# A relational graph network with attention and experts: the loads at the start and the order of the last block are changed

**Trace summary.** One profiled execution on the slowest core, in us unless ns is written; L12 is line 12 of the kernel. 1 busy time (PEld: TensorE's weight loads), 2 busy tenths in 40 slices (PEclk: granted clock), 3 DMA queues, 4 the chain that ended last, 5 costly groups with the idle time before them and its releaser, 6 DMA issues.

```text
span 6531.2 us, 82572 instructions
## 1 busy us (share of the span) xinstructions
PE 5414.8 (83%) x22990; PEld 4056.3 (62%) x22990; DVE 2018.7 (31%) x5385; ACT 1063.2 (16%) x2755; POOL 4629.2 (71%) x4909
## 2 busy tenths in 40 slices
PE   8977777777777778888888888887888888888888
PEld 3445555555555546666666666665777777777776
DVE  3321211121221223232323333333444444444444
ACT  2211111111111111111111111111222222222222
POOL 1057777777777767777777777776777777777775
PEclk9988888888888889999999999999999999999999
DMA  6654444444444444555445444445333334333433
GB/s 194 180 154 137 137 137 136 137 137 137 137 137 137 137 143 145 147 145 146 146 148 149 147 145 147 146 146 149 115 115 115 116 115 115 115 116 115 115 115 90
DMA packets 354283, 887.87 MB, mean 136 GB/s; under 512 B 86138, under 2 KB 179198, under 8 KB 335527
## 3 DMA queue, kind: packets, MB, share of 16 engines
q0 software_dynamic: 232080, 633.91, 33.1%
q10 hardware_dynamic: 114472, 243.54, 12.8%
q1 hardware_dynamic: 7350, 5.61, 0.3%
HBM read 697.11 MB, written 185.60 MB: 135 GB/s over the span
## 4 chain that ended last, share of the span: by engine, by line
POOL 48%; PE 27%; issue 16%; DMA 4%; ACTq 3%; ACT 1%; POOLq 1%; DVE 0%; DVEq 0%; SPq 0%
POOL ring L497 48%; PE ps_out L1381 10%; PE ps_y L1347 7%; DMA ring<-table,gather_idx 3%; PE ps_tr L1548 2%; PE ps_b L1536 1%; PE ps_c L1347 1%; PE ps_b L1347 1%; PE ps_c L1536 1%; PE ps_y L1634 1%; ACTq L609 1%; ACTq L730 1%; ACT y_stage L513 1%; ACTq L689 1%; ACTq L690 0%
## 5 line engine op out<-in xcount | busy, mean ns | idle before, releaser
L497 POOL DMA_INDIRECT ring<-table,gather_idx x4836 | 4584.5, 948 | 1517.8 <-issue 1487.1
L1381 PE MATMUL ps_out<-ring,onehot 128*125 x8400 | 2250.9, 421 | 708.8 <-SPq L424 670.2
L1381 PEld LDWEIGHTS ps_out<-ring,onehot 128*125 128x125 f32 x8400 | 1704.4, 210 | 1134.6 <-issue 858.8
L1347 PE MATMUL ps_y<-W,hT 128*125 128x512 f32 (+1 forms) x2400 | 1016.2, 563 | 0.9 <-ACT hT L560 0.9
L819 DVE COPY y_stage<-ps_y 125x512 f32<-125x512 f32 x150 | 103.7, 691 | 2427.8 <-PE ps_y L1347 2404.1
L1381 PE MATMUL ps_out<-ring,onehot_more 128*125 x2448 | 657.3, 418 | 135.8 <-SPq L424 91.2
L1347 PEld LDWEIGHTS ps_y<-W,hT 128*125 128x125 f32 x2400 | 455.4, 192 | 399.2 <-issue 372.0
L978 DVE TENSOR_TENSOR onehot<-targets,ps_out 128x500 f32<-128x500 f32 x1050 | 646.0, 670 | 172.2 <-issue 117.1
L1381 PEld LDWEIGHTS ps_out<-ring,onehot_more 128*125 128x125 f32 x2448 | 474.5, 203 | 290.1 <-issue 221.3
L513 ACT COPY y_stage<-ps_y 125x512 f32<-125x512 f32 x350 | 204.9, 585 | 1638.2 <-PE ps_y L1347 1633.0
L978 DVE TENSOR_TENSOR onehot_more<-targets,ps_out 128x250 f32<-128x250 f32 x612 | 240.8, 414 | 592.5 <-PE ps_out L1381 474.3
(11 more groups left out here) (194 smaller groups left out, 3224.3 us busy)
## 6 DMA issues: line engine op xcount, KB each, us to landing
table<-y_stage ACTq DMA_DIRECT2D x147, 896.0 KB
ring<-table,gather_idx POOLq DMA_INDIRECT x4836, 3.3
table<-y_stage ACTq DMA_DIRECT2D x147, 104.0 KB
xn_in<-xn_scratch ACTq DMA_DIRECT2D x100, 125.0 KB
base<-y_stage ACTq DMA_DIRECT2D x100, 125.0 KB
base_in<-base ACTq DMA_DIRECT2D x100, 125.0 KB
x_in<-in_x_dram ACTq DMA_DIRECT2D x76, 125.0 KB
xn_scratch<-xn_in ACTq DMA_DIRECT2D x50, 125.0 KB
```

Of the source, the lines that this page charges most:

```text
L497: nc.gpsimd.indirect_dma_start(ring[0:n, c * D:(c + 1) * D], None, table[l], bass.IndirectOffsetOnAxis(ap=gather_idx[0:n, tile:tile + 1].b ...
L1347: last = nc.tensor.matmul(BANK[phase][b][0:WIN, 0:n], hT[parity][:, k, :], W[:, k, b * 2 * D:b * 2 * D + n], start=(k == 0), stop=(k == K ...
L1381: return nc.tensor.matmul(ps_out[w % 2][0:WIN, 0:D], lhsT, ring[:, bass.ds(slot + j * D, D)], start=first, stop=last)
```

**Starting point.**

| what | value |
|---|---|
| median of three runs | 6539.37 us |
| the profiled execution, its own time | 6533.36 us |
| span in its trace | 6531.2 us |
| TensorE busy | 5414.8 us (83%) |
| GpSimd busy | 4629.2 us (71%) |
| VectorE busy | 2018.7 us (31%) |
| ScalarE busy | 1063.2 us (16%) |
| gathers: 4836 indirect DMA issues, mean | 948 ns |

**Reference program.**

```python
xn = layernorm(x)
h = xn
for l in range(3):                       # graph layers
    # every edge sends h[src] @ W[l][type] to its target
    h = segment_sum_by_type(h[src]) @ W[l] + h @ root[l] + bias[l]
    h = relu(h) if l < 2 else sigmoid(h)
x = x + h + mix(xn)                      # linear attention and a feed-forward of 1024
x = x + moe(layernorm(x))                # router, top 2 of 8 experts, 256 x 256 each, gelu
```

**Patch.** The first weights are loaded in eight parts with a semaphore for each product; blocks 1 to 3 of x are loaded from SyncE; ScalarE copies block 0's transposes ahead of its store and load issues. In the tail of phase 3 VectorE takes the last block's sum and layer norm ahead of the previous block's experts 4 to 7, and ScalarE stores the previous block later and loads the exponential's table ahead of the tanh. The loop that frees ring places comes after the evictions in phases 1 and 2 and is left out in phase 3.

```diff
--- before.py
+++ after.py
@@ -221,6 +221,7 @@
         bounds_tr = sem("bounds_tr")
         bounds_done = sem("bounds_done")
         W_loaded = sem("W_loaded")
+        W0_loaded = [sem(f"W0_loaded{b}") for b in range(4)]
         gnn_bias_loaded = sem("gnn_bias_loaded")
         mix_loaded = sem("mix_loaded")
         moe_loaded = sem("moe_loaded")
@@ -360,8 +361,11 @@
         @block.sync
         def _(sp):
 
+            for i in range(1, 4):
+                sp.dma_start(x_bufs[i][:, :], t["x"][i * WIN:(i + 1) * WIN, :]).then_inc(x0_loaded[i], 16)
             sp.wait_ge(x0_loaded[3], 16)
-            sp.wait_ge(W_loaded, 16 * K)
+            for b in range(4):
+                sp.wait_ge(W0_loaded[b], 16 * K)
 
             sp.wait_ge(prep_zeroed, 1)
             for name, dst in (("src", prep_i), ("edge_type_8", prep_t), ("dst", prep_d)):
@@ -573,20 +577,26 @@
                     act.dma_start(W[:, :, R * D:ROWS * D],
                                   t["L0_gnn_roots"][l].rearrange("(k p) e -> p k e", p=128)).then_inc(W_loaded, 16)
 
-            for i in range(4):
-                act.dma_start(x_bufs[i][:, :], rows(t["x"], i)).then_inc(x0_loaded[i], 16)
-                if i == 1:
-                    load_W(0)
+            act.dma_start(x_bufs[0][:, :], rows(t["x"], 0)).then_inc(x0_loaded[0], 16)
+            for b in ORDERS[0]:
+                for k in range(K):
+                    act.dma_start(W[:, k, b * 2 * D:(b + 1) * 2 * D].rearrange("p (r e) -> p r e", r=2),
+                                  t["L0_gnn_weights"][0, 2 * b:2 * b + 2, k * 128:(k + 1) * 128, :]
+                                  .rearrange("r p e -> p r e")).then_inc(W0_loaded[b], 16)
+            act.wait_ge(consts_made, 5)
+            warm(ACT.Copy)
 
 
             def phase0(cur, prev):
                 w, parity, turn = cur
                 act.wait_ge(xn_ready, w + 1)
+                if w == 0:
+                    copy_hT(0, cur)
                 act.dma_start(rows(xn_dram, w), xn_in[parity][:, :]).then_inc(xn_stored[parity], 16)
                 if w + 4 < NW:
                     act.dma_start(x_bufs[w % 4][:, :], rows(t["x"], w + 4)).then_inc(x0_loaded[w % 4], 16)
-                copy_hT(0, cur)
-                if prev:
+                if prev:
+                    copy_hT(0, cur)
                     phase0_tail(prev)
 
             def phase0_tail(win):
@@ -760,7 +770,10 @@
                 if prev:
                     squash(prev)
                     copy_hT(3, prev)
-                    experts(prev)
+                    logits_exp(prev)
+                    gelus3(prev, range(E))
+                    if w < NW - 1:
+                        store_out(prev)
 
             def squash(win):
 
@@ -798,10 +811,13 @@
                 store_out(win)
 
             def phase3_tail(win):
+                warm(ACT.Exp)
                 squash(win)
-                warm(ACT.Exp)
                 copy_hT(3, win)
-                experts(win)
+                logits_exp(win)
+                store_out(window(win[0] - 1))
+                gelus3(win, range(E))
+                store_out(win)
             windows(act, phase3, phase3_tail)
             for i in range(2):
                 act.wait_ge(out_stored[i], 16 * (NW // 2))
@@ -1050,9 +1066,12 @@
                         set_nodes(w)
                     body(window(w), prev, units(w))
                 summing(l, NW - 1)
+                tail(window(NW - 1))
+
+            def free_rest():
+
                 with dve.Fori(0, frees_left) as _:
                     dve.sem_inc(slots_free, 1)
-                tail(window(NW - 1))
 
             def phase1(cur, prev, step):
                 w = cur[0]
@@ -1075,6 +1094,7 @@
 
             def phase1_tail(win):
                 evac_y(1, win)
+                free_rest()
                 take_qk(win[0])
             nc.vector.memset(v_all[:, :, D:VW], 1.0)
             layer(0, phase1, phase1_tail)
@@ -1255,7 +1276,7 @@
                     take(prev, range(0, 4))
                     take_b2(prev)
                 step(6)
-                if prev:
+                if prev and cur[0] < NW - 1:
                     take(prev, range(4, E))
 
             def whole_block(win):
@@ -1270,6 +1291,7 @@
 
             def phase3_tail(win):
                 assert layer_out(win) == P3_CHAIN
+                take(window(win[0] - 1), range(4, E))
                 whole_block(win)
             layer(2, phase3, phase3_tail)
 
@@ -1342,6 +1364,8 @@
                         pe.wait_ge(y_evac_dve, dve_blocks_before(phase, w) + 1)
                     if phase and b == 3:
                         pe.wait_ge(y_evac_dve, dve_blocks_before(phase, w) + 2)
+                    if phase == 0 and w == 0:
+                        pe.wait_ge(W0_loaded[b], 16 * K)
                     n = 2 * D if b < 4 else D
                     for k in range(K):
                         last = nc.tensor.matmul(BANK[phase][b][0:WIN, 0:n], hT[parity][:, k, :],
@@ -1353,8 +1377,6 @@
                 w, parity, _ = cur
                 pe.wait_ge(xn_ready, w + 1)
                 transform(0, cur, xn_in[parity])
-                if w == 1:
-                    pe.wait_ge(W_loaded, 16 * K)
                 if prev:
                     products(0, prev)
                 if ROWS_AT <= w < ROWS_AT + TB:
@@ -1431,7 +1453,7 @@
                 transform(phase, win, h_sum)
 
             pe.wait_ge(mix_loaded, 16 * N_MIX)
-            pe.wait_ge(W_loaded, 16 * (2 * K + 1))
+            pe.wait_ge(W_loaded, 16 * (K + 1))
 
             def phase1(cur, prev, unit):
                 w = cur[0]
@@ -1516,7 +1538,7 @@
             pe.wait_ge(mid_ops, 5)
 
 
-            pe.wait_ge(W_loaded, 16 * (3 * K + 2))
+            pe.wait_ge(W_loaded, 16 * (2 * K + 2))
 
             def xhat_transposed(win):
                 pe.wait_ge(xhat_ready, win[0] + (NW + 1))
```

**Effect.** Change in run time: -0.13%.

The changed kernel took 6530.51 us, the median of 20 runs (6523.79 to 6536.66), against 6539.42 us for the kernel before in 20 runs (6536.49 to 6543.09): 8.9 us less. The ratio is 0.9987, with a 95% interval of 0.9981 to 0.9993. The forecast was 12.4 us less, with a range of 6521 to 6533 us. The profiled execution of the changed kernel is the fastest of its 20 (6523.79 us); what is read from the traces comes from that one execution and one of the kernel before (6533.36 us).

The account below looks back on a forecast made before the run. The prediction held that the change acts at the program's two ends, not in the gather stream filling most of it: 6539.4 less 5 (start), 7 (tail) and 0.4 (other layer ends) gives 6527 us, range 6521 to 6533.

Parts of the forecast that it names:

- The start: Start of the program: VectorE's idle before the third block's statistics goes, gaining 5.4 us at the first product; 5 us survive.
- its term of 7 us: Tail after the last sum matmuls: 6.3 us of waits go, 1.2 us from higher clock, 0.5 us given back; 7 us.
- The two terms that lead to the layer norm: Tail: VectorE's add no longer waits behind the previous block's expert sums, 3.5 us; the freeing loop's idle goes, 2.8 us.
- the second: Tail, between the add and the next operation: 3.27 us idle, read as the freeing loop for 2.8 us, which goes.
- The third term: Last block's first up-projections: shorter TensorE pause gives higher clock, 1.2 us; moved sums and one store issue return 0.5 us.
- The loops of the other two layer ends: Ends of the other two layers: moving the loop that frees ring places yields about 0.4 us.
- The way to slower: Start: eight weight issues block ScalarE's queue, the 17.35 us stall comes twice; 6544 us. Chance of over 0.2% slower 0.04.

**Why the prediction was right in direction and range, and where it failed.**

The measured time, 6530.51 us, is 8.9 us below the time before (6539.42 us). The main cause is the tail: the last block's sum and layer norm no longer wait for the previous block's expert sums (3.6 us) nor for the loop that frees ring places and what goes with it (2.8 us). In the profiled execution the tail, from the last sum matmul to the last store, is 5.4 us shorter (31.87 to 26.51 us), and with the tail and the loop changed alone the kernel took 6523.76 us, against 6531.39 us for the kernel before on the same chip. The start, booked at 5 us, was worth 1.5 us at the first gather in that pair of executions and 0.4 us with the start changed alone, where two kernels with the same start differ by 0.9 us. So the time fell inside the range of 6521 to 6533 us because the tail came out near its term of 7 us (5.4 to 7.4 us) and the range was wide enough for most of the start to be lost; that it could be lost this way had not been foreseen.

**The start: the failed step.** The prediction said that 5.4 us would be gained at the first product and that 5 of them would survive. At the first product 4.15 us were gained (14.53 to 10.38 us), because the first block's load, now with three others and the weights beside it, lands later: VectorE had it by 4.17 us before, and waits for it until 5.79 us now. Which of those loads delays it was not isolated. "Issuing engines are not separate DMA queues" in the Trainium skill's page "DMA: Bandwidth & Descriptors" says that loads from several engines run on the same 16 DMA engines and interleave; this trace agrees, by those two times.

The larger miss is the survival. The head start was 4.2 us at block 3, 0.2 us at block 9, and 1.5 us at the first gather (390.66 to 389.13 us). With the start changed alone the kernel had 0.4 us left at the first gather. What uses it up is the passage of two lists of edge targets, 1.6 MB in 125 and 124 rows, which takes 20.5 us with the DMA engines busy for a third. The scratch stores of normalized blocks, 125 rows as well, wait in it (16.6 to 17.4 us for one), and so do the table stores; VectorE idled up to 8.35 us for such stores before and up to 9.82 us after, and TensorE up to 5.00 and 9.03 us for VectorE. SyncE issues the edge loads ahead of these lists once all the first weights have landed, at 13.74 us before and 13.79 us after: a faster start does not move them. It does move the table stores into them, and the passage comes later: 30.7 to 51.4 us after 25.4 to 46.0. With the lists loaded behind block 12 in both kernels, the start was worth 4.18 us at the first gather and 4.0 us in the median time (6520.92 against 6524.94 us). The evidence is the first gather and not the time: with the start changed alone the median time was 3.3 us below the kernel before (6528.12 against 6531.39 us, not clear of noise), which 11 runs cannot tell from 4.0 us. The biases and mixing weights, the small loads beside which the prediction saw the scratch stores queue, are not it: with them held back in both kernels the head start of 3.3 us was gone at block 5, and the one with the start was 1.7 us slower, which is within noise (6529.96 against 6528.27 us). That table stores are what puts the lists off was read from the packets and issue times, and not isolated by a run.

The Trainium skill's "DMA: Bandwidth & Descriptors", "Why a DMA increments its semaphore by 16 and not by 1", says that a transfer from these queues runs on the largest number of engines up to 16 that divides the sizes of both sides' slowest dimension longer than one. For 125 rows that is 5 of 16, 0.31, and for 124 rows 4. The traces agree: the DMA share is 0.34 and 0.35 in stretches that the lists and transfers of 125 rows fill, and in 4 us of the kernel before (36 to 40 us) exactly five packets were under way for 79% of the time and never fewer. Lists cut into rows whose number 16 divides were not tried.

**The tail.** The two terms that lead to the layer norm, 3.5 and 2.8 us, came out at 3.61 and 2.80 us: right in sum. The reading of the second was half right. The loop does fill the time, six turns of about 0.55 us; but with the order changed and the loop kept, the turns took 0.34 us and the idle time was 1.77 us, against 0.48 without the loop, so only 1.3 of the 2.8 us are the loop's own once the order is changed. Why the turns are slower behind the expert sums stays open.

The third term, 1.2 us from the faster clock (read from two groups of matmuls that differ by 1.80 us) less 0.5 us for the work moved back, failed in this trace: 1.05 us were lost behind the layer norm (25.49 us to the last store, 24.44 before). The pause did shrink, from 8.54 to 2.13 us, and the first 16 up-projections took 2.72 us and not 3.75. But this gain ended in a wait. The expert sums that were moved back stood in VectorE's order ahead of the softmax, which began 0.96 us after its matmuls and not 0.11; ScalarE's gelus stand behind the softmax, and TensorE idled 1.02 us for them. The next matmuls began 8.86 us behind the layer norm and not 9.32: 0.46 us were left. The rest was lost to the clock, which was at 1.2 GHz (0.50) from 6500 to 6503 us and at 0.55 on average in the next four; the second 16 took 3.10 us and not 1.95. With the tail and the loop changed alone those matmuls also began 8.86 us behind the layer norm, but the clock was back at 2.4 GHz by 6503 us and the part behind the layer norm took 23.43 us, 1.0 us less than before. In four traces with the new order that part took 23.41, 23.43, 24.08 and 25.49 us, in four with the old one 24.12 to 24.98. So the tail is worth 5.4 to 7.4 us without the loop, by how long the clock stays low; the predicted 7 us lie in that band.

**The loops of the other two layer ends**, put at 0.4 us, gave nothing that can be seen. From the last gather of phase 1 to the first of phase 2 it is 20.67 us before and 20.68 after; from phase 2 to phase 3 it is 20.24 and 22.40 us, but it varies from 20.2 to 22.5 us among the kernels whose loops were not moved.

**The middle.** A further 2.2 us between the profiled executions lie between the first and the last gather (6100.9 and 6098.8 us). In the eight profiled executions of this case it takes 6097.2 to 6102.7 us, and the three shortest are of kernels whose loops were not moved. No effect of the change was found in it.

**The way to slower**, that eight weight issues block ScalarE's queue and a long wait comes twice, did not come about: the eight issues took 5.25 us, ending before the first transpose, and one scratch store of such length came (16.62 us), as before (17.35 us).

**What to carry to other kernels.**

A head start in a phase is worth its length only if the transfers behind it start earlier too. Look for the first long wait behind the gain, ask which transfers fill it and what releases them, and book the gain only then: here the lists were tied to the landing of the weights, and 4.2 us shrank to between 0.4 and 1.5 us. When a store waits and the DMA share is low, as 0.34 here, sort the packets by size, find the owner of the large ones, and look at the number of its rows. In a tail, read from the last shared operation to the end term by term. What stands before it in the same engine's order can be moved behind it, but look at what it then stands ahead of: here the move won 3.6 us and put the softmax off by 0.85 us, with TensorE waiting at the end of that path.

**What the runs showed of the hardware that was not expected.**

- Lists of 125 and 124 rows of 6600 bytes took 20.4 to 22.8 us for 1.6 MB, 72 to 81 GB/s, in every kernel and at either place; the DMA share was 0.34 to 0.35 in stretches where nothing wide ran beside them. Four scratch stores of the other queue took 16.6 to 20.7 us to land behind them.
- A loop of one semaphore increment on VectorE costs 0.34 or 0.55 us a turn, depending on what stood before it.
- TensorE's granted clock fell to 0.50 in the tail in each of three traces compared, after a pause of 8.54 us and also after pauses of 2.13 and 2.14 us; how much of the tail then ran at 1.2 GHz differed between two executions with the same order of work, by 2.06 us of time.
